# Between two attentions of a fused tower: weights split by GpSimd, and the tiles of values made in another order

## What was changed

The load of the raw weights W2R no longer goes to BIG after the last layer norm of the stage but to the first probabilities' buffers in PA, as soon as these are free: after the last product with the values and the last sum of probabilities, behind the last spreading of reciprocals in SyncE's order. GpSimd, no longer VectorE, copies and subtracts (four instructions each) before it takes up its work of the layer norms. TensorE makes all 16 tiles of values directly behind the queries and keys, ahead of the wait for the images. ScalarE's order is as before: all 16 evictions of queries and keys, then the 16 of values. Each value tile has one of four banks and waits, from the fifth on, for ScalarE to have emptied it.

```diff
-        W2R = BIG[:, 9408:9408 + 6 * C]
+        W2R = PA[:, 0:6 * C]
...
-            wait_normed(sp, 1, 3, 3)
+            sp.wait_ge(pv_done, KB * NU)
+            sp.wait_ge(psum_step, 7 * NU)
             sp.dma_start(W2R, a["w2qkv"]).then_inc(w_loaded, 16)
...
-            wait_normed(pool, 1, 2, 0)
             pool.wait_ge(psum_step, 7 * NU)
+            pool.wait_ge(ring1_ready, len(RING1))
+            pool.wait_ge(w_loaded, 16)
+            for i in range(2):
+                new, old = w2_parts(W2h, 3 * C * i), w2_parts(W2R, 3 * C * i)
+                for part in range(2):
+                    nc.gpsimd.tensor_copy(new[part], old[part]).then_inc(w2_high, 1)
+            pool.wait_ge(w2_high, 4)
+            for i in range(2):
+                low, raw, new = w2_parts(W2l[i], 0), w2_parts(W2R, 3 * C * i), w2_parts(W2h.bitcast(F32), 3 * C * i)
+                for part in range(2):
+                    nc.gpsimd.tensor_tensor(low[part], raw[part], new[part], ALU.subtract).then_inc(w2_done, 1)
 
             x_work(1, 3)
...
+            act.wait_ge(w2_done, 4)
             for n, (m, b) in enumerate(M2):
...
             layer_norms(1, before1)
-            dve.wait_ge(w_loaded, 16)
-            for i in range(2):
-                new, old = w2_parts(W2h, 3 * C * i), w2_parts(W2R, 3 * C * i)
-                for part in range(2):
-                    link(nc.vector.tensor_copy(new[part], old[part]))
-            for i in range(2):
-                low, raw, new = w2_parts(W2l[i], 0), w2_parts(W2R, 3 * C * i), w2_parts(W2h.bitcast(F32), 3 * C * i)
-                for part in range(2):
-                    ins = nc.vector.tensor_tensor(low[part], raw[part], new[part], ALU.subtract)
-                ins.then_inc(w2_done, 1)
             for n, (m, b) in enumerate(M2):
...
-            pe.wait_ge(w2_done, 2)
+            pe.wait_ge(w2_done, 4)
             for n in range(16):
...
+            for t in range(TB):
+                v2_tile(t)
             pe.wait_ge(consts, 10 + 1)
             pe.wait_ge(q2_low, 16)
             for w in range(AHEAD):
                 for e in range(2):
                     b2_job(2 * w + e)
-                if w < TB:
-                    v2_tile(w)
             pe.wait_ge(q2_high, 16 + TB)
             m2_job(0)
```

More of the change, by code:

```diff
@@ L217, in tower @@
         wl_done = sem("wl_done")
+        w2_high = sem("w2_high")
         w2_done = sem("w2_done")
```

## The program it belongs to

```python
h = h + attn(_layernorm(h), qkv_w, qkv_b, proj_w, proj_b)      # first attention
x = _layernorm(h)
nl, ns = _ln(x[:B2], n1l_g, n1l_b), _ln(x[B2:], n1s_g, n1s_b)
qkv = (xp @ w_qkv).reshape(B2, N, 3, H, hd).transpose(2, 0, 3, 1, 4)
a = softmax(einsum('bhnd,bhmd->bhnm', q, k) * scale)           # second attention, hd = 16
o = einsum('bhnm,bhmd->bhnd', a, v)
```

## Baseline

| quantity | value |
|---|---|
| time, median of 3 | 1308.33 us (1308.15 to 1309.9) |
| the profiled execution's own time | 1304.91 us |
| its span in the trace | 1303.1 us |
| mean granted TensorE clock | 0.939 |
| busy: TensorE / VectorE / ScalarE / GpSimd | 85% / 63% / 50% / 36% |
| chain that ended last: TensorE / VectorE / ScalarE / issue / DMA | 69% / 16% / 5% / 5% / 2% |

### Profiler output for the unedited kernel

The page is one execution under the profiler, slowest core; times in us unless marked ns, Lnnn a source line. Parts: engine busy times, 40 slices in busy tenths (PEclk is TensorE's granted clock), DMA queues, the critical chain, the costliest instruction groups (busy, mean ns, idle before and its releaser), DMA issues.

```text
span 1303.1 us, 14696 instructions
## 1 busy us (share of the span) xinstructions
PE 1113.6 (85%) x5484; PEld 617.7 (47%) x5484; DVE 817.2 (63%) x1246; ACT 647.5 (50%) x793; POOL 475.4 (36%) x224
## 2 busy tenths in 40 slices
PE   2557999999999999999999756798888888867998
PEld 2555554444444444544444654542222223226888
DVE  5655766766677677677764465578888887616000
ACT  2443555444545454454444134147878876835233
POOL 3121765766576576657668111040000000003300
PEclk9889999999999999999999887569999999977999
DMA  5933121211111211211110004701211111000000
GB/s 138 131 102 108 34 57 25 57 43 39 49 49 35 55 45 31 62 25 49 49 33 13 12 1 155 275 1 37 72 39 57 54 38 37 7 25 1 25 13 13
DMA packets 45314, 68.10 MB, mean 52 GB/s; under 512 B 11238, under 2 KB 32041, under 8 KB 45017
## 3 DMA queue, kind: packets, MB, share of 16 engines
q1 hardware_dynamic: 32700, 60.89, 17.5%
q10 hardware_dynamic: 12544, 6.29, 1.6%
HBM read 26.15 MB, written 20.45 MB: 36 GB/s over the span
## 4 chain that ended last, share of the span: by engine, by line
PE 69%; DVE 16%; ACT 5%; issue 5%; DMA 2%; SPq 2%; ACTq 0%; POOL 0%; DVEq 0%; POOLq 0%
PE PS L1231 13%; PE PS L1216 8%; PE PS L1182 7%; PE PS L1363 7%; PE PS L1317 6%; PE PS L1217 6%; DVE MC L1001 5%; PE PS L1157 5%; PE PS L1469 4%; PE PS L1432 3%; DVE STAT L821 2%; PE PS L1305 2%; PE PS L1280 2%; DVE BIG L925 1%; PE PS L1124 1%
## 5 line engine op out<-in xcount | busy, mean ns | idle before, releaser
L556 POOL TENSOR_TENSOR PA<-PA 128x1024 f32<-128x1024 f32 x144 | 344.5, 2393 | 53.9 <-ACT PA L695 47.3
L903 DVE TENSOR_REDUCE MC<-PS 128x1 f32<-128x1024 f32 x192 | 233.5, 1216 | 147.0 <-PE PS L1182 145.5
L695 ACT ACTIVATE PA<-PS 128x1024 f32<-128x1024 f32 x192 | 195.6, 1026 | 202.1 <-PE PS L1217 201.4
L1001 DVE TENSOR_REDUCE MC<-PS 128x1 f32<-128x512 f32 x384 | 239.9, 684 | 52.5 <-PE PS L1317 52.4
L748 ACT ACTIVATE PA<-PS 128x1024 f32<-128x1024 f32 x192 | 194.1, 1024 | 62.9 <-PE PS L1349 60.6
L1231 PE MATMUL PS<-PA,V 128*64 128x512 f32 x768 | 207.4, 617 | 17.9 <-ACT DRO L677 9.4
L1317 PE MATMUL PS<-QK 64*128 64x512 f32 x384 | 145.8, 491 | 35.5 <-DVE MC L1001 26.9
L1216 PE MATMUL PS<-QK 128*128 128x512 f32 x384 | 172.0, 448 | 0.0
L1217 PE MATMUL PS<-QK 128*128 128x512 f32 x384 | 152.7, 398 | 0.0
L519 POOL COPY BIG<-BIG 128x256 f32<-128x256 f32 x12 | 4.8, 402 | 403.7 <-ACT BIG L629 403.7
L1349 PE MATMUL PS<-QK 64*128 64x512 f32 x384 | 135.1, 467 | 18.3 <-ACT QK L728 15.6
(11 more groups left out here) (158 smaller groups left out, 1365.7 us busy)
## 6 DMA issues: line engine op xcount, KB each, us to landing
QK<-QK SPq DMA_DIRECT2D x48, 256.0 KB, 2.9
VD<-BIG ACTq DMA_DIRECT2D x16, 384.0 KB, 3.4
V<-VD SPq DMA_DIRECT2D x12, 512.0 KB, 3.9
DRO<-RQ SPq DMA_DIRECT2D x192, 32.0 KB, 1.8
QK<-QI SPq DMA_DIRECT2D x12, 512.0 KB, 3.7
QK<-KI SPq DMA_DIRECT2D x12, 512.0 KB, 4.7
KI<-PA SPq DMA_DIRECT2D x12, 384.0 KB, 7.5
QI<-QK SPq DMA_DIRECT2D x6, 384.0 KB, 6.9
```

The costliest lines, as they stand in the source:

```text
L556: nc.gpsimd.tensor_tensor(psum_of(u), prob(g), psum_of(u), ALU.add).then_inc(psum_step, 1)
L695: nc.scalar.activation(prob(g).rearrange("p (x n) -> p x n", x=2), slot(k), ACT.Exp, scale=D1 ** -0.5)\
L903: nc.vector.tensor_reduce(MC[:, u % 2, i:i + 1], B1, AX.XY, ALU.max, negate=True).then_inc(rowmax, 1)
L1001: nc.vector.tensor_reduce(MC2[:, n % 2, i, e, hh:hh + 1], PS[:, (2 * w + e) % 3, :], AX.X, ALU.max)\
```

## Expected

The prediction took a chain over all engines between the attentions, not one full engine, as the bound. Extra rows starting 10.9 us earlier, less 1 us for VectorE's norms, gave 9.9 us saved: 1298.5 us, range 1294 to 1305.

## On the chip

The edit saved 1.0% of the run time.

The kernel takes 1296.81 us with the change (median of 7 runs, 1289.71 to 1299.06) against 1309.57 us before (median of 7, 1306.06 to 1310.43), run beside each other. The ratio is 0.9895, with a 95% interval of 0.9871 to 0.992: 10 to 17 us faster, and surely faster.

The account below looks back on a forecast made before the run.

Parts of the forecast that it names:

- The weights' split: Before the first attention's queries and keys: weights split some 20 us earlier, so TensorE starts them 3.4 us sooner.
- The clock holds over the gap: TensorE's wait for the images: gap shrinks to 2 or 3 us, clock stays 1.00, twelve value tiles at 0.65 us each.
- The maxima at VectorE's pace: After the value tiles: 44 maxima at 0.62 us each, 27.3 us, plus 0.7 for the first split of maxima.
- One microsecond for VectorE beside GpSimd's split: During the weights' split on GpSimd: VectorE's norms beside it cost 1 us, taken off the 10.9 us saved.
- The rival by which GpSimd holds up the norms: GpSimd's copies and subtractions delay VectorE's layer norms, the stage ends some 15 us later: 1313 us; no separate chance given.
- the rival by which the clock falls: TensorE's clock falls to 0.50 in the gap, twelve tiles take 15.7 us, 8 us lost: 1306 us; no separate chance given.

## Afterwards

### Why the prediction was right

The main cause of the gain: before, TensorE's clock fell to 0.50 (1.2 GHz) while it waited for the images of queries and keys, the copies that come back from DRAM, and stayed there through the first maxima, where it had to alternate a tile of values (1.31 us) with a pair of scores (0.72 us). A pair of row maxima, which VectorE alone would take in 1.20 us, therefore took 2.03 us, sixteen times. The change makes the tiles inside the wait, at a clock of 1.00, where they take 0.58 us, and the 44 maxima then run at VectorE's pace: 26.1 us from the first maximum to the extra rows (the matmuls that open the second attention's steady loop) instead of 38.9. All sixteen tiles put only 2.7 us in front of the first maximum. Two runs show the cause. With the tiles moved alone the kernel took 1294.64 us against 1304.54 and the part from the first maximum on was 26.1 us. With GpSimd splitting the weights and the tiles left in their old place that part was 38.9 us and the kernel took 1299.85 us; with 36 useless matmuls put into the wait of that kernel, which held the clock at 1.00, the part was 26.5 us and the kernel took 1286.70 us. A third run bounds what the order alone is worth: with the tiles ahead of all maxima, but held back until the images had landed, the work from the projection to the extra rows was only 0.7 us shorter than in the old order.

The clock in the wait of the kernel before, in its stretches (us of the stretch; busy time of TensorE's matmuls and weight loads, VectorE, ScalarE, GpSimd; then granted clock, DMA share, GB/s):

```profile
813.00:815.00 2.00, 0.52 (x3) 0.06 (x1) 1.28 (x2) 0.90 (x2) 0.00 (x0) 1.00 0.92 295
815.00:817.00 2.00, 0.00 (x0) 0.00 (x0) 0.00 (x0) 0.43 (x1) 0.00 (x0) 1.00 0.18 66
817.00:819.00 2.00, 0.00 (x0) 0.00 (x0) 1.28 (x2) 0.64 (x2) 0.00 (x0) 0.59 0.66 197
819.00:821.70 2.70, 0.00 (x1) 0.03 (x2) 0.00 (x0) 0.00 (x0) 0.00 (x0) 0.50 1.03 401
821.70:854.30 32.60, 32.60 (x114) 22.86 (x114) 20.59 (x32) 4.98 (x15) 0.00 (x0) 0.50 0.62 221
```

TensorE stops at about 813.5 us; its clock is 1.00 until 817 and 0.50 when the images land. After the change it stands still for 2.2 us only, and the clock stays at 1.00 through the tiles. The Trainium skill says in "TensorE: Matmul & The Clock Gate", section "HAM oscillation — how this bites in real kernels", that a wait for DMA between groups of matmuls can throttle the engine again, so that the next group starts cold. The rows agree for the start of the group.

Step by step:

- **The weights' split, forecast at 3.4 us.** Right: queries and keys start 3.8 us earlier after the projection (70.72 us, not 74.50), and 3.4 us earlier with the split alone, where the kernel took 0.9964 of the time before. The split itself was forecast some 20 us earlier and came over 40 us earlier (done at 752.6 us, not 792.9), which changes nothing: once it is off the path, GpSimd's last low part of the activations sets the start.
- **The clock holds over the gap, 0.65 us a tile.** Right in its mechanism, a little high: 0.58 us. The tiles were forecast to end 32.8 us after the start of queries and keys (822.5 less 789.67); they ended 31.7 us after it (827.73 less 796.06). This term was mis-sized by 1.2 us: 0.85 by the pace of twelve tiles, and 0.5 because the forecast's own sum, 814.2 and twelve times 0.65, gives 822.0 and not 822.5, less 0.2 for a later start of the twelve.
- **The maxima at VectorE's pace, 28.0 us from the last tile to the extra rows.** Right, and a little high: 26.6 us (827.73 to 854.33). The 0.62 us was 5.58 us for nine scores divided by nine; but the last of them runs to its end, 0.8 us, and maxima and scores follow each other at 0.60. Nor do all 44 maxima lie ahead of the extra rows: these wait for the 44th score, and it waits (`row2` in `b2_job`) for the 41st maximum only.
- **One microsecond for VectorE beside GpSimd's split.** Not seen. GpSimd split the weights from 747.0 to 752.6 us. The line below sums up VectorE's additions of the projection around that time in the kernel after (minimum, median and maximum in ns; start of the first and last in us); the one that fell within the split, at 750.19 us, is no longer than the others:

```profile
L976 DVE TENSOR_TENSOR HT<-PS,HT x8: 347/356/358, 745.5 to 763.7; 128x192 f32<-128x192 f32 x8
```

- **The rival by which GpSimd holds up the norms (1313 us)** fell with the same line and with the 3.8 us at the start, and **the rival by which the clock falls (1306 us)** with the clock of 1.00 over all the tiles. Its price was too high as well: where the clock had fallen ahead of the tiles, sixteen took 11.74 us, and not twelve 15.7.
- **What the forecast did not see** is that the clock alone would have been enough. It took the tiles out of the maxima's way; with the clock at 1.00 they cost 0.4 us there (26.53 us against 26.13).

Together the forecast was 9.9 us from 1308.33, that is 1298.5 us; measured were 1296.81 us, 12.8 less than the 1309.57 beside it. The saving was thus forecast 2.9 us too small; that the times lie only 1.7 us apart is luck, since the kernel before took 1.2 us more here than in the runs from which the forecast started. From the projection to the extra rows the change gave 13.8 us: the missing 4 are the larger saving at the start (0.4), the tiles (1.2), the maxima (1.4) and the microsecond for GpSimd, all errors to the same side. The spread between executions, over 9 us from the fastest to the slowest of seven, is larger than what is left between the forecast and the median.

### What to carry to other kernels

Look at the granted clock of a stretch before reading its pace: a stretch in which TensorE is busy throughout at 0.50 may be limited by the wait ahead of it and not by its own work. Where TensorE waits for a transfer, put real work that needs nothing of that transfer into the wait; it is hidden, and it keeps the clock for what follows. If there is none, matmuls into a bank that is overwritten anyway can keep the clock too: here they brought the old order from 1299.85 to 1286.70 us.

### What the runs showed of the hardware

- The clock came back in one kind of work and not in another, though TensorE was busy at every moment in both. Tiles of values alone, begun at 0.50 at 817.5 us, were at 1.00 from 822.9 us on. The same tiles alternating with pairs of scores on 64 rows stayed at 0.50 for all of 32.6 us. Begun at 1.00, that same alternation kept 1.00 for all of 20.1 us. So this mixture stayed in whichever state it was entered. The Trainium skill says in "TensorE: Matmul & The Clock Gate", section "Part 1: The HAM clock gate (the "warmup" mystery)", that "the default state is throttled, and activity releases the throttle". The tiles that were held back until the images had landed agree, since their own work brought the clock back; the 32.6 us at 0.50 show that an engine which the profile calls busy need not be released.
- Scores alone, at the maxima's pace, let the clock fall again: in the kernel after it is 1.00 as the maxima begin, 0.76 over 827.4 to 833 us and 0.50 from there, with no cost, because VectorE was the limit.
- VectorE can be held up for as long as an instruction of GpSimd runs. The products that scale the first attention's outputs read two tensors of SBUF. In the kernel after, one that began while GpSimd was adding up probabilities ended 0.54 us after GpSimd's instruction did and took 2.67 us; with GpSimd idle one takes 0.68 us:

```profile
725.73 2.35 POOL L558 TENSOR_TENSOR PA<-PA 128x1024 f32<-128x1024 f32 x1
725.95 2.67 DVE L938 TENSOR_TENSOR BIG<-DRO 64x512 f32<-64x512 f32 x1 [6.30 <-DMA DRO<-RQ]
...
744.10 0.68 DVE L938 TENSOR_TENSOR BIG<-DRO 64x512 f32<-64x512 f32 x1 [6.30 <-DMA DRO<-RQ]
```

  The additions that read one operand from PSUM took 0.347 to 0.358 us, the one beside GpSimd's split too, though there GpSimd's instruction was another (a subtraction of 128x384). The Trainium skill states this in "GPSIMD Engine Reference", section "1. Specifications": the interfaces to SBUF are shared with VectorE, with contention for instructions with two SBUF inputs. The rows agree.
